# RWKV recurrence in chunks of 64 tokens, with compact 64x64 score squares and one scan over eight states

## The edit

The chunk of the recurrence becomes 64 tokens: level 64 is gone, and the state is passed on 8 times a sequence instead of 4. The squares are 64x64, two a group, and the levels compute 64 keys by 32 queries (only the later halves of the blocks) in one instruction pair. The compact squares are used as the scores themselves, so that the full `S`, its clearing on GpSimd and the copies of squares into it go. All four stretches of 128 tokens are turned, and the key-value sums are formed from 64-row operands in two passes. One scan on VectorE of 128 channels by 4 heads x 32 values x 8 steps makes all states of a sequence; GpSimd lays out its decay factors. The diff, cut to its core:

```diff
@@ -31,10 +31,11 @@
 
 H, DK, DV = 4, 128, 32
 C = 128
-LEVELS = [1, 2, 4, 8, 16, 32, 64]
+LEVELS = [1, 2, 4, 8, 16, 32]
 MASKED = 4
-SQ = 32
+SQ = 64
 NSQ = C // SQ
+STEPS = SEQ // SQ
 MIX, LR = 5, 64
 
 I = 352
...
         decay, S = (sb(s, [P, U, T, H, C]) for s in ("decay", "S"))
-        totals = {l: sb(f"totals{l}", [P, U, T, H, C >> l]) for l in range(1, NL + 1)}
-        squares = sb("squares", [P, U, TH, SQ])
-        scores = lambda u: S[:, u, :, :, :].rearrange("p t h c -> p (t h) c")
+        totals = {l: sb(f"totals{l}", [P, U, T, H, C >> l]) for l in range(1, NL)}
+        totals[NL] = sb(f"totals{NL}", [P, U, H, STEPS])
+        squares = lambda u: flat(S, u)[:, 0:TH * SQ].rearrange("p (g c) -> p g c", c=SQ)
+        step_totals = lambda u: flat(S, u)[:, TH * SQ:]
         v = sb("v", [P, U, T, P])
         lowrank_parts = sb("lowrank_parts", [2 * LR, U, N], F32R)
         spare = decay[:].rearrange("p u t h c -> p (u t h c)")
         silu_g, o = (spare[:, a * U * N:(a + 1) * U * N].rearrange("p (u n) -> p u n", u=U) for a in range(2))
-        state = spare[:, 2 * U * N:2 * U * N + U * (T - 1) * H * DV].rearrange("p (u t h v) -> p u t h v", u=U, t=T - 1, h=H)
+        state = spare[:, 2 * U * N:].rearrange("p (u x) -> p u x", u=U)
+        state_of = lambda u, s, j: state[:, u].rearrange("p (x s) -> p x s", s=STEPS)[:, j * DV:(j + 1) * DV, s]
         g = sb("g", [P, U, N])
         flat = lambda t, u: t[:, u, :, :, :].rearrange("p t h c -> p (t h c)")
...
@@ -968,14 +971,17 @@
             return flat(t, u).rearrange("p (n two h) -> p n two h", two=2, h=h)
...
-        BLOCKWISE = len(LEVELS) - MASKED
-        level_bank = [1, 0, 2, 3, 0, 1, 2]
+        BLOCKWISE = NL - MASKED
...
         parity = lambda t: t.rearrange("p t (n two) -> p t n two", two=2)
         EVEN, ODD = 0, 1
-        product = lambda u, l, n=SQ: quad[u][:].rearrange("p b c -> p (b c)")[:, level_bank[l] * N:level_bank[l] * N + TH * n].rearrange("p (g c) -> p g c", c=n)
+        product = lambda u, l, n=SQ // 2: quad[u][:].rearrange("p b c -> p (b c)")[:, level_bank[l] * N:level_bank[l] * N + TH * n].rearrange("p (g c) -> p g c", c=n)
+        outer = lambda u: quad[u][:, STATE_BANK:STATE_BANK + 2, :].rearrange("p b c -> p (b c)")
+        outer_of = lambda u, s, j: outer(u).rearrange("p (x s) -> p x s", s=STEPS)[:, j * DV:(j + 1) * DV, s]
 
         centered_ready, square_ready, var_ready, log_ready, rstd_ready = (
             sem(s) for s in ("centered", "square", "var", "log", "rstd"))
...
@@ -1045,19 +1056,28 @@
...
                 own_bonus(k_copied, uk, k, ODD, u, uk_ready)
...
             for l in range(3, NL + 1):
                 later_totals(l)
-
-        FRONT_STEPS, LAST_STEPS = 3, range(NL + 1, NL + 7)
+            for u in range(U):
+                pool.wait_ge(v_mm[u], 1)
+                pool.wait_ge(total_ready[u], H + NL - 1)
+                by_step = step_totals(u).rearrange("p (h v s) -> p h v s", h=H, s=STEPS)
+                nc.gpsimd.memset(by_step[:, :, :, 0], 0.0).then_inc(totals_set[u], 1)
+                nc.gpsimd.tensor_copy(by_step[:, :, :, 1:],
+                                      broadcast(totals[NL][:, u, :, 1:], 2, DV)).then_inc(totals_set[u], 1)
+
+        FRONT_STEPS, LAST_STEPS = 3, range(NL + 1, NL + 8)
...
@@ -1161,13 +1181,13 @@
                     last = mm(bank[u][1][:, t * C:(t + 1) * C], z(u, 3)[:, t * C:(t + 1) * C], vW, start=True, stop=True)
                 last.then_inc(v_mm[u], 1)
 
-            def square_products(u, l, keys, queries):
+            def square_products(out, u, keys, queries):
 
                 for g in range(TH):
                     for n in range(NSQ):
                         own_square = slice(n * SQ, (n + 1) * SQ)
-                        last = mm(product(u, l)[own_square, g, :], keys[:, u, g // H, g % H, own_square],
-                                  queries[:, u, g // H, g % H, own_square], start=True, stop=True)
+                        last = mm(out[own_square, g, :], keys[:, u, g // H, g % H, own_square],
+                                  queries(g // H, g % H, n), start=True, stop=True)
                 return last
 
             def near_products(u):
@@ -1175,7 +1195,8 @@
                 pe.wait_ge(v_ready[u], 1)
                 pe.wait_ge(uq_ready[u], H)
                 pe.wait_ge(uk_ready[u], H)
-                square_products(u, 0, uk, uq).then_inc(near_mm[u], 1)
+                square_products(product(u, 0, SQ), u, uk,
+                                lambda t, j, n: uq[:, u, t, j, n * SQ:(n + 1) * SQ]).then_inc(near_mm[u], 1)
 
             def level_products(u, l):
 
@@ -1187,65 +1208,62 @@
                     pe.wait_ge(k_scaled[u], l - 1)
                     pe.wait_ge(q_scaled[u], l - 1)
                 if l == 2:
...
+                    pe.wait_ge(g_ready[u], 1)
                 elif l == 3:
...
+                    pe.wait_ge(merged[u], 2)
                 elif l == 4:
...
+                    pe.wait_ge(merged[u], 1)
+                later = lambda t, j, n: q[:, u, t, j, n * SQ:(n + 1) * SQ].rearrange("p (n two h) -> p n two h", two=2, h=h)[:, :, 1, :]
+                square_products(product(u, l), u, k, later).then_inc(level_mm[u], 1)
 
             def last_products(u, s):
                 B = bank[u]
                 if s == NL + 1:
 
                     pe.wait_ge(k_scaled[u], NL - 1)
...
                     pe.wait_ge(merged[u], MASKED)
...
+                    for t in range(T):
+                        if t >= 2:
+                            pe.wait_ge(copied[u], t - 1)
                         for j in range(H):
...
+                            last = tr(B[TURN_BANK[t]][:, j * C:(j + 1) * C], k[:, u, t, j, :], eye)
                         last.then_inc(turned[u], 1)
...
+                elif s in (NL + 2, NL + 3):
+
+                    pe.wait_ge(kT_ready[u], T)
+                    if s == NL + 3:
+                        pe.wait_ge(kv_mm[u], 1)
+                    for t in range(T):
+                        for pair in range(H // 2):
+                            for n in range(NSQ):
+                                j = pair + H // 2 * ((n + s - NL) % 2)
+                                own = slice(n * SQ, (n + 1) * SQ)
+                                last = mm(outer_of(u, NSQ * t + n, j), kT[own, u, t, j, :], v[own, u, t, j * DV:(j + 1) * DV],
+                                          start=True, stop=True)
+                    last.then_inc(kv_mm[u], 1)
+                elif s == NL + 4:
 
                     pe.wait_ge(q_scaled[u], NL - 1)
                     for t in range(T):
...
+                        for n in range(NSQ):
+                            own = slice(n * SQ, (n + 1) * SQ)
+                            if NSQ * t + n == 1:
+                                pe.wait_ge(state_step[u], 1)
+                            for j in range(H):
+                                out = B[O_BANK + n][j * DV:(j + 1) * DV, t * SQ:(t + 1) * SQ]
+                                last = mm(out, v[own, u, t, j * DV:(j + 1) * DV], squares(u)[own, t * H + j, :], start=True,
+                                          stop=(NSQ * t + n == 0))
+                                if NSQ * t + n:
+                                    last = mm(out, state_of(u, NSQ * t + n - 1, j), q[:, u, t, j, own], start=False, stop=True)
                     last.then_inc(o_mm[u], 1)
...
+                elif s == NL + 5:
 
                     pe.wait_ge(o_ready[u], 1)
                     mm(B[2], center, o[:, u, :], start=True, stop=True).then_inc(centered_ready[u], 1)
...
+                elif s == NL + 6:
                     pe.wait_ge(square_ready[u], 2)
                     mm(B[3], mean, square[:, u, :], start=True, stop=True).then_inc(var_ready[u], 1)
...
+                elif s == NL + 7:
                     if u == 0:
                         keep_warm(nc, B[0], x[:, 0:N], 2)
                     pe.wait_ge(o_step[u], 2)
@@ -1276,7 +1294,10 @@
             for l in range(2, NL):
                 for u in range(U):
                     level_products(u, l)
...
+            in_order(last_products, LAST_STEPS[:1])
+            for u in range(U):
+                in_order_of(last_products, LAST_STEPS[1:3], u)
+            in_order(last_products, LAST_STEPS[3:])
 
         @block.scalar
         def _(act):
@@ -1364,35 +1385,29 @@
             def level_copies(u, l):
 
                 h = LEVELS[l]
-                if l == MASKED:
-                    act.wait_ge(cleared[u], 1)
-                    act.wait_ge(merged[u], MASKED)
-                    for n in range(NSQ):
-                        own_square = slice(n * SQ, (n + 1) * SQ)
-                        last = A(scores(u)[own_square, :, own_square], squares[own_square, u], ACT.Copy)
-                    last.then_inc(spread_out[u], 1)
+                act.wait_ge(merged[u], MASKED)
                 act.wait_ge(level_mm[u], l)
-                act.wait_ge(spread_out[u], 1)
```

(115 more changed lines are left out.)

5 lines of the change are left out of this document (removed).

## The computation

```python
def rwkv6_scan(q, k, v, w, u):          # w = -exp(...), so exp(w) is a decay in (0, 1)
    h0 = jnp.zeros((B, H, K, V))
    def step(h, xs):
        qi, ki, vi, wi = xs
        kv = ki[..., :, None] * vi[..., None, :]
        oi = jnp.einsum('bhk,bhkv->bhv', qi, h + u[None, :, :, None] * kv)
        h = h * jnp.exp(wi)[..., None] + kv
        return (h, oi)
    ...
o = rwkv6_scan(r, k, v, w, bonus)
...
o = (o - mu) * rsqrt(var + EPS) * gn_w + gn_b
o = o * (g * sigmoid(g))
return o @ o_W.T
```

## Where the time went without the edit

| What | Value |
|---|---|
| time, median of 3 runs | 296.61 us (294.07 to 296.68) |
| span of the profiled core | 296.2 us |
| span of the 8 cores | 286.0 to 296.2 us |
| TensorE busy | 245.3 us (83%) |
| VectorE busy | 185.4 us (63%) |
| ScalarE busy | 126.1 us (43%) |
| GpSimd busy | 83.3 us (28%) |

### One profiled run, no edit

One profiled execution on the slowest core, in us unless ns is written; L12 is line 12 of the kernel. 1 busy time (PEld: TensorE's weight loads), 2 busy tenths in 40 slices (PEclk: granted clock), 3 DMA queues, 4 the chain that ended last, 5 costly groups with the idle time before them and its releaser, 6 DMA issues. The chain is left out here.

```text
span 296.2 us, 6606 instructions; the slowest of 8 cores (286.0 to 296.2 us)
## 1 busy us (share of the span) xinstructions
PE 245.3 (83%) x2717; PEld 182.7 (62%) x2717; DVE 185.4 (63%) x325; ACT 126.1 (43%) x276; POOL 83.3 (28%) x98
## 2 busy tenths in 40 slices
PE   6998897699989699988884989945458999879486
PEld 2343466699989699966322666635458893735263
DVE  0497477347849669410359794737667336579992
ACT  2463271133432144330743997470383515634241
POOL 3000001748666755440002499720000000000400
PEclk9999986599999979999999799975556999999879
DMA  6999205201111110015000000000000000000001
GB/s 151 317 325 316 78 14 131 53 27 46 35 45 42 45 34 29 28 38 142 1 0 0 0 2 0 7 4 4 4 2 6 0 2 0 3 0 0 0 28 43
DMA packets 8909, 14.84 MB, mean 50 GB/s; under 512 B 1456, under 2 KB 6544, under 8 KB 8880
## 3 DMA queue, kind: packets, MB, share of 16 engines
q1 hardware_dynamic: 6352, 10.89, 12.6%
q0 software_dynamic: 1472, 3.02, 3.3%
q10 hardware_dynamic: 1056, 0.52, 0.7%
HBM read 11.87 MB, written 2.56 MB: 49 GB/s over the span
## 5 line engine op out<-in xcount | busy, mean ns | idle before, releaser
L611 POOL DMA_INDIRECT moe_picked<-moe_rows_dram,moe_token x23 | 24.4, 1061 | 53.7 <-DVE moe_token L701 47.7
L625 POOL DMA_INDIRECT moe_back_dram<-moe_y_rows,moe_dest x23 | 25.9, 1128 | 24.3 <-ACT moe_y_rows L885 21.4
L742 DVE TENSOR_TENSOR moe_h<-moe_b,moe_silu 128x512 f32<-128x512 f32 x23 | 15.8, 686 | 25.5 <-ACT moe_silu L879 9.5
L1169 PE MATMUL l1a_quad<-l1a_q_pair,l1a_k_pair 128*32 128x32 f32 x1280 | 17.1, 223 | 13.6 <-issue 13.5
L803 PE MATMUL moe_b<-moe_picked_t,moe_staged 128*128 128x128 f32 x184 | 27.0, 292 | 1.1 <-issue 1.0
L811 PE MATMUL moe_b<-moe_picked_t,moe_staged 128*128 128x128 f32 x184 | 26.1, 285 | 0.8 <-issue 0.8
L1692 POOL TENSOR_TENSOR ffn_h<-ffn_v,ffn_scale 128x704 f32<-128x704 f32 x2 | 3.4, 1676 | 82.0 <-DVE ffn_v L200 82.0
L821 PE MATMUL moe_y<-moe_staged_down,moe_h 128*128 128x128 f32 x184 | 25.3, 282 | 1.1 <-issue 1.1
L1169 PEld LDWEIGHTS l1a_quad<-l1a_q_pair,l1a_k_pair 128*32 128x32 f32 x1280 | 15.7, 135 | 17.0 <-issue 17.0
L803 PEld LDWEIGHTS moe_b<-moe_picked_t,moe_staged 128*128 128x128 f32 x184 | 24.8, 208 | 1.4 <-issue 1.3
L811 PEld LDWEIGHTS moe_b<-moe_picked_t,moe_staged 128*128 128x128 f32 x184 | 23.7, 200 | 1.7 <-issue 1.7
(11 more groups left out here) (278 smaller groups left out, 517.8 us busy)
## 6 DMA issues: line engine op xcount, KB each, us to landing
moe_weights<-in_moe_weights SPq DMA_DIRECT2D x8, 768.0 KB, 14.5
l_wide<-in_l_wide SPq DMA_DIRECT2D x1, 856.5 KB, 17.9
x<-in_x SPq DMA_DIRECT2D x2, 256.0 KB, 4.6
moe_rows_dram<-moe_rows SPq DMA_DIRECT2D x2, 256.0 KB, 2.7
moe_back<-moe_back_dram SPq DMA_DIRECT2D x2, 256.0 KB, 4.3
moe_back<-moe_back_dram ACTq DMA_DIRECT2D x2, 256.0 KB, 4.9
out_x<-x SPq DMA_DIRECT2D x4, 128.0 KB, 1.9
moe_picked<-moe_rows_dram,moe_token POOLq DMA_INDIRECT x23
```

The source lines that it names most:

```text
L611: pool.indirect_dma_start(out=picked[:, b, :], out_offset=None, in_=rows_dram, in_offset=bass.IndirectOffsetOnAxis(ap=token[:, b:b + 1], a ...
L625: pool.indirect_dma_start(out=back_dram, out_offset=bass.IndirectOffsetOnAxis(ap=dest[:, b:b + 1], axis=0), in_=y_rows[:, b, :], in_offset ...
L742: TT(h[:, b % DEEP, :], b3[b % 2][:], silu[:, b % 2, :], ALU.mult).then_inc(h_ready, 1)
L1169: last = mm(product(u, l)[own_square, g, :], keys[:, u, g // H, g % H, own_square], queries[:, u, g // H, g % H, own_square], start=True, ...
```

## Measured

Slower: a run takes 12.9% more time than it did.

| What | Before | After |
|---|---|---|
| time, median | 296.32 us (4 runs, 294.07 to 296.68) | 333.73 us (4 runs, 333.57 to 333.89) |
| ratio after to before | | 1.1289, 95% interval 1.1237 to 1.134 |
| span of the profiled core | 296.2 us | 331.3 us |
| TensorE busy | 245.3 us | 296.2 us |
| TensorE instructions (matmul) | 2717 | 2215 |

A forecast was written before the change was run, and what follows sets the result against it. VectorE was to become the bound in the levels, in place of TensorE. Levels 12 us less, sums and turns about 2 us more, output 3 us more: net gain put at about 7.5 us, 289 us, range 283 to 296.5.

The forecast's parts named there:

- the output: Output stage: grows from 112 to about 240 small instructions; at the rate of the levels, 3 us more than 4.4 us.
- the idle time put down to issue: Levels, TensorE: after each 1.93 us batch of about 128 matmuls, an equally long idle time; 3.87 us start to start.
- the gain of 12 us: Levels: with 64-wide squares side by side and VectorE the bound, they end near 220 us and not at 232.5.
- the key-value sums: Behind the levels: 48 to 128 instructions on half the rows, four turns for three; about 2 us more than 7.6 us.
- The scan: VectorE: one scan of 1,024 elements replaces five short operations, twice the 1.21 us of 512, mostly beside TensorE.
- The forecast's own way to the other side, 301 us: Levels and sums: no 64-wide overlap, products twice as long, half clock; near 301 us. Chance of slower by over 1%: 0.09.

## Review

### Why the prediction was wrong

The forecast was 289 us, 7.5 us less than before; the time rose to 333.7 us.

- **Main cause, missed.** The forecast priced the output by its count of instructions: about 240 small ones for 112, at the rate of the levels, 3 us more than the stretch of 4.4 us. This is the step that failed: it looked at the number of instructions and not at their shapes. In the new output each 64-row product of the compact scores is followed by a 128-row product of the state, and TensorE does not overlap products of the two heights: each starts 0.354 us after the last, 112 times, so the stage took 39.6 us where it had taken 3.3 us. In the kernel before, score and state products alternated as well, but all had 128 rows. With the same instructions sorted, all 64-row products of a sequence first, the stage took 4.96 us and the kernel 295.84 us, beside 297.6 us for the kernel before. With all 128 rows read in both kinds of product and the order left alternating (this adds the other chunk's scores, so the output is not the one wanted), it took 5.1 us and the kernel 297.53 us. With the four heads of a step grouped, 28 groups for 112, it took 10.5 us and the kernel 303.11 us. At the granted clock of 0.50, four products start together in 0.21 us where no height changes, in 0.375 us behind a change, and a single one between two changes takes 0.354 us. So most of the loss is that the four heads no longer run side by side (112 groups for 28), and the smaller part is the 0.16 us that a change adds to a group of four.
- The Trainium skill, "TensorEngine Tiling (Array Packing)", section Key Properties, says that changing the tiling mode, and not merely the tile, drains TensorE. By that rule, with the row height as part of the mode, the sorted order should be fast and the alternating one slow; the trace agrees, with 0.354 us a product alternating and four products of one mode in 0.21 us, both at a granted clock of 0.50.
- **The half clock is a second part of that loss.** The stage ran at a granted clock of 0.50, which had already fallen in the sums ahead of it (1.00 in their first 2 us, 0.50 from 232 to 237 us), with TensorE busy nearly throughout. With dense products put ahead of it, the same alternation cost 0.246 us a product while the clock was 1.00; the kernel took 339.4 us with them. So of the 36.3 us that the stage grew by, up to 12 go with the clock; 1.7 us are left in the sorted order, which took 4.96 us for 3.3; the rest goes with the alternation. The following stage, to the first product of the last layer, also took 11.7 us for 9.3 us, with a granted clock of 0.78 for its window.
- **Right in direction: the levels get shorter, and the idle time put down to issue is gone.** They end about 7 us earlier (mean of eight cores), but by the rows of the profiled core little of that comes from halving the instructions. From the second merge of the near part to the last scaling, the profiled core took 35.3 us before and 27.8 us after, 7.5 us less, and the last level that was dropped had taken 6.1 of them (from one pair of scalings to the pair two behind it); about 1.4 us are left for the rest, an estimate. **Too large: the gain of 12 us.** It rested on two 64-wide squares running side by side as the four 32-wide ones did, about 2 us for a level and sequence, so that VectorE would be the bound. In the levels before and after the clock was granted at 0.50. There 64 instructions of 128x64 weights took 3.45 us, 54 ns each, where 128 of 128x32 weights took 1.93 us, 15 ns each. So the step is 3.41 us for the 3.87 us before, and TensorE stays the bound: each of the last three pairs of scalings waited 1.05 us for it. The forecast's sums were off as well, by less: its four pairs with merges, four without and two merges make 25.4 us of VectorE work at its own prices and not 23, and its 12 us less, 2 and 3 us more make 7 us and not 7.5.
- **Too small: the key-value sums.** Forecast were 2 us more for the sums and the turned keys together; the sums took 10.9 us for 6.5 us, the stretch of turned keys 0.6 us more. The first 32 of the 128 instructions took 1.98 us at the full clock, and a run of 32 at the half clock took 3.62 us in other cores and kernels. Four runs of 1.98 us with the three short gaps of 0.15 us would be 8.4 us, an estimate, so the half clock is most of the miss.
- **The scan was sized right.** 2.29 us against twice 1.21; the first ran beside the sums of the other sequence, the second beside the output. Reading its states as weights with a step of 8 elements cost nothing that shows: read from adjacent elements (other values than the states wanted) the stage took 39.3 us and the kernel 334.62 us, and with the step kept the sorted stage took 4.96 us.
- **The forecast's own way to the other side, 301 us, is not what happened.** The 64-wide squares did not overlap and the sums ran partly at the half clock, as it said, but the levels had been at 0.50 before as well, and in the sorted order both together left the kernel at 295.84 us, level with before. What made it 333.7 us was in neither the forecast nor this rival.

The balance closes. From the last scaling to the last addition of the mixing, the profiled executions show 20.9 us before and 64.3 us after as a mean of eight cores: 43.4 us more. The parts on the profiled core are 36.3 (output), 4.4 (sums), 2.4 (the stage behind) and 0.6 (turned keys), 43.7 us. Against them stand the 7 us of the levels, which leaves 36.3 us; the mean span of the eight cores grew by 36.2 us, from 290.4 to 326.7 us. In the sorted kernel the same distance is 27.6 us, 6.6 us more than before, and its levels end 6.6 us earlier: the two cancel, and without the alternation the kernel is level with before: 0.4% faster, with an interval from 0.8% to nothing.

What stays open: what share of the 3.45 us of a level batch is the loading of the wider weights and what the products, and so why two 64-wide squares did not run side by side. No run separated them. Nor did a run show why the clock fell in the sums and stayed at 0.50 through the alternating stage. In the sorted kernel and in the one with all rows it came back to 1.00 within the stage; with the heads grouped it stood at 0.50 for the whole 10.5 us.

### What to carry to other kernels

Read the shapes of neighbouring matmuls before counting them: where rows of the operands change from 64 to 128 from one product to the next, price each group between two changes at 0.25 us at the full clock (measured for one product in it) and 0.35 to 0.38 us at the half clock, whether one product stands in it or four, and sort the products by row height. Using all rows is as fast even though it doubles the multiplications, but the added rows must then hold what adds nothing. Halving the number of instructions by doubling their width pays only as far as the wide ones still overlap; here four 32-wide squares did and two 64-wide ones hardly did. A stage in which TensorE shows 100% busy can still get little done: compare starts of single instructions, and look at the granted clock.

### What the hardware showed that was not expected

- Between two changes of row height, a group of fp32 products takes about the same time whether one or four products stand in it: 0.354 and 0.375 us at the granted clock of 0.50. Without a change of height, four take 0.21 us.
- TensorE was shown busy for 39.6 of 39.6 us, and the clock was granted at 0.50 for all of it. With dense products ahead of it the clock stood at 1.00 and then fell during the alternation, with no idle time in between.
- Products of 64-row operands with 128 columns of weights took 1.98 / 32 = 62 ns an instruction at the full clock in the key-value sums after. The 128-row ones before, also at the full clock, took 101 ns from start to start: eight of them lie between the starts of these two rows, 0.81 us apart.

```profile
234.15 0.98 PE L1226 MATMUL l1a_quad<-l1a_v,l1a_q_pair 128*128 128x32 f32 x8
234.96 0.47 PE L86 MATMUL l1a_quad<-x 128*128 128x128 f32 x2
```

Here the smaller height, in alternating halves of the rows, was faster for each instruction.
